# The end of a mixture of experts: first batch's sum and last norm moved to VectorE, and an earlier GpSimd drain

## The chip, the cores and the metric

The program runs on one core of one Trainium2 chip. The metric is the time of one execution on the device, in microseconds (us). Engines: TensorE (PE; PEld is its weight load), VectorE (DVE), ScalarE (ACT), GpSimd (POOL) and SyncE (SP). DMAs are issued from the queues of SP, ACT and POOL; those of POOL here are indirect (a table of row numbers says where each row goes).

## What is computed

A chain of layers over an input of 8 x 512 rows of 256 float32 values: differential attention, a two-layer local-attention transformer, diffusion attention, and a mixture of experts, each as `x = x + layernorm(layer(layernorm(x)))`. The change touches the mixture alone:

```
gates = softmax(xf @ gate_w); topw, topi = top_k(gates, 2); topw /= sum(topw)
h = gelu(_ln(einsum('td,edh->teh', xf, w1) + b1, ln1_g, ln1_b))
y = einsum('teh,ehd->ted', h, w2) + b2
out = _ln(einsum('ted,te->td', y, combine) + xf, ln_g, ln_b)
...
x = x + _layernorm(_L1_ffn_ref(_layernorm(x), ...))
```

Here `xf` is the normalised input of the layer, `combine` holds the two weights of each row, and `_ln` is a layer norm with gain and bias.

## The kernel before

The kernel is seven stages, one after the other; each is a block with one instruction list per engine and ends with a drain on every engine and a barrier (line 37, then the clearing of the stage's semaphores and a second barrier, lines 38 and 39). The order of all work is written out by hand; engines meet through semaphores.

The mixture is the last stage (`expert_mixture`). The input has B = 8 batches of 512 rows, NT = 4 tiles of P = 128 rows. Rows are scattered to a table in DRAM, sorted by expert: the first EARLY = 3 batches during the stage before (24 indirect DMAs from GpSimd at L3161), the other five in this one (40, at L3317). Then 71 blocks of 128 rows go through their expert, and the output `y` of each block is scattered by GpSimd (`send`, L3340) into `mixed`, a table in DRAM with two rows of results for each row of input. The buffers of `y` are HOLD = 4.

What follows is the end of the program, which the change rewrites. For each batch b:

- SP loads the 512 x 2 rows of results into `got[:, b % 3]` in one DMA of 1 MB (`load_results`, L3302), after all sends have landed. Load 1 waits for load 0, loads from 3 on wait for TensorE to be done with the buffer.
- ACT multiplies the results by their weights in place, four tiles for k = 0, then four for k = 1 (`weigh`, L3552).
- PE adds `h[b]` (the normalised input) and the two weighted results in PSUM by multiplying them with the identity (`sum_results`, L3497; a float32 matmul is two instructions, so eight for `h` and sixteen for `got`). The sums of batch b lie in `ps_z`, `ps_t`, `ps_h`, `ps_y` in turn.
- DVE takes statistics of the sum (`sum_stats`, L3735, L3739), POOL takes the inverse root (`root_of_sum`, L102 and L104), DVE scales by gain and bias (`scale_output`, L3747, L3752) and takes the statistics of the second norm (`output_stats`, L3759, L3765).
- POOL takes the root of that variance, the negative mean and their product (`root_of_output`, L102, L104, L3368, L3371), ACT applies the norm (`norm_output`, L3562), POOL adds the input (`add_input`, L3375), and ACT's queue stores the batch (`store`, L3568).

On DVE the statistics of batch s stand before the scaling of batch s - 1. On POOL a turn is: root of sum s, root of output s - 1, input of batch s - 2. SP waits at the end for all stores (L3310).

Of the kernel before, what the change touches and what calls it, by code (L numbers as in the profile page):

```python
# [109 lines left out]
def normalise(nc, dst, src, mv, rstd, t):  # L110

    return nc.vector.tensor_scalar(dst, src, mv[:, t, 0:1], rstd[:, t:t + 1], ALU.subtract, ALU.mult)  # L112
# [2817 lines left out]
def expert_mixture(nc, side, ident, x_dram, out_dram, sorted_dram, mixed_dram, w, con):  # L2930
# [238 lines left out]
    def run(following):  # L3169
# [63 lines left out]

        got_in, weighted, sum_psum = [signal(f"got_in{i}", 16) for i in range(3)], signal("weighted", 2), signal("sum_psum")
        sum_linked, out_linked, scaled_once, out_scaled = signal("sum_linked"), signal("out_linked"), signal("scaled_once"), signal("out_scaled")
        roots_sum, roots_out = InverseRoots(ctx, nc, "d_roots_sum", 1), InverseRoots(ctx, nc, "d_roots_out", 1)
# [3 lines left out]

        sums = lambda b, t: (ps_z, ps_t, ps_h, ps_y)[b % 4][t // 2][:, t % 2 * D:(t % 2 + 1) * D]
        biases = [(b1[:, :], w["b1"].rearrange("e h -> (e h)").partition_broadcast(P)),
# [6 lines left out]
        def _(sp):  # L3249
# [46 lines left out]
            def load_results(b):  # L3296
                if b >= 3:
                    sp.wait_ge(sum_psum.sem, sum_psum.at(b - 3, 1))
                elif b == 1:
                    sp.wait_ge(got_in[0].sem, got_in[0].at(1, 0))  # L3300
                lo = HOLD * P + 2 * b * N
                sp.dma_start(got[:, b % 3, :, :, :], mixed_dram[lo:lo + 2 * N, :].rearrange("(t p k) d -> p t k d", p=P, k=2))\  # L3302
                  .then_inc(got_in[b % 3].sem, 16)

# [8 lines left out]
        def _(pool):  # L3313
# [39 lines left out]
            for s in range(BLOCKS + 3):  # L3353
# [4 lines left out]
                if s + 2 < BLOCKS:  # L3358
                    find_goals(s + 2)

            def root_of_sum(b):
                roots_sum.step(pool, b, 0, rstd_sum[:, b % 2, :], mv_sum[:, b % 2, :, 1], EPS, neg_half[:, :])

            def root_of_output(b):
                if b >= 1:
                    pool.wait_ge(out_normed.sem, out_normed.at(b - 1, 1))
                roots_out.step(pool, b, 0, rstd_out[:, :], mv_out[:, :, 1], EPS, neg_half[:, :])
                nc.gpsimd.tensor_scalar(neg_mean[:, :], mv_out[:, :, 0], -1.0, None, ALU.mult).then_inc(mean_taken.sem, 1)  # L3368
                pool.wait_ge(mean_taken.sem, mean_taken.at(b, 1))
                pool.wait_ge(roots_out.ready.sem, roots_out.ready.at(b, 1))  # L3370
                nc.gpsimd.tensor_tensor(shift[:, :], neg_mean[:, :], rstd_out[:, :], ALU.mult).then_inc(shifted.sem, 1)  # L3371
# [6 lines left out]
            for s in range(B + 2):  # L3378
                if s < B:
                    root_of_sum(s)  # L3380
                if 0 <= s - 1 < B:
                    root_of_output(s - 1)
                if s >= 2:
                    add_input(s - 2)

        @block.tensor
        def _(pe):
# [98 lines left out]
            def sum_results(b):  # L3486
                if b >= 4:
                    pe.wait_ge(scaled_once.sem, scaled_once.at(b - 4, 1))
                elif b == 3:
                    pe.wait_ge(y_ready.sem, y_ready.at(BLOCKS, 0))  # L3490
                if b < EARLY:
                    pe.wait_ge(h_again.sem, h_again.at(b, 1))
                for k in range(-1, 2):
                    if k >= 0:
                        pe.wait_ge(weighted.sem, weighted.at(b, k + 1))
                    for t in range(NT):
                        last = nc.tensor.matmul(sums(b, t), ident[:, :], h[b][:, t, 1:D + 1] if k < 0 else got[:, b % 3, t, k, :],  # L3497
                                                start=k < 0 and t % 2 == 0, stop=k == 1 and t % 2 == 1)
                last.then_inc(sum_psum.sem, 1)

            for b in range(B):
                sum_results(b)

        @block.scalar
        def _(act):
# [60 lines left out]
            def store(b):  # L3566
                act.wait_ge(out_ready.sem, out_ready.at(b, 1))
                act.dma_start(out_v[b], last_norm[:, b % 2, :, :]).then_inc(stored[b % 2].sem, 16)  # L3568

            act.wait_ge(paired.sem, paired.at(LATE, 0))  # L3570
            for s in range(B + 4):
                if s < B:
                    weigh(s, 0)
                    weigh(s, 1)
                if 0 <= s - 3 < B:
                    norm_output(s - 3)
                if s >= 4:
                    store(s - 4)

        @block.vector  # L3580
        def _(dve):
# [138 lines left out]
            for s in range(BLOCKS + 4):  # L3720
# [6 lines left out]
                if 0 <= s // 16 - 1 < EARLY and s % 16 < NT:  # L3727
                    norm_again(s // 16 - 1, s % 16)

            def sum_stats(b):  # L3730
                dve.wait_ge(sum_psum.sem, sum_psum.at(b, 1))
                if b >= 1:
# [24 lines left out]
            def output_stats(b):  # L3757
# [8 lines left out]
                last.then_inc(roots_out.given.sem, 1)  # L3766

            for s in range(B + 1):
                if s < B:
                    sum_stats(s)  # L3770
                if s >= 1:
                    scale_output(s - 1)
                    output_stats(s - 1)

        own.close()
# [115 lines left out]
```

## Time and profile before

| | us |
|---|---|
| median of 3 runs | 4095.0 |
| lowest and highest | 4086.05, 4095.9 |
| profiled execution | 4087.91 |
| its span in the trace | 4086.2 |
| last scatter of expert outputs issued | 3987.7 |
| last batch's store issued | 4075.7 |

The rows below come from that one profiled execution; times count from the start of its span. In a row of a line of code, "L3752 DVE x4" is four instructions of line 3752 on VectorE; a name ending in q (POOLq, SPq) is the engine's sequencer, which handles waits, drains and DMA issues that are not counted as busy.

### The profile page before, as it was taken

What the parts mean: (1) busy time and instruction counts of PE and PEld (TensorE: products, weight loads), DVE (VectorE), ACT (ScalarE), POOL (GpSimd) and SP (SyncE); (2) the same over time, 40 slices, a digit from 0 to 9 for tenths busy, and PEclk for the clock granted to TensorE, in tenths of its full rate; (3) what the DMA queues carried; (4) which work ended last, traced back from release to release, by engine and by line L of the source; (5) the groups of instructions that cost most, each with busy time, mean ns of one, the idle gap of its engine ahead of it and who ended that gap; (6) DMA issues with size and microseconds to landing.
All of it is one profiled execution on the core that took longest, in us unless ns stands there. A gap on an engine that the chain in (4) does not pass through costs nothing. (4 is left out here: it accounts for less than half of the span.)

```text
span 4086.2 us, 60583 instructions
## 1 busy us (share of the span) xinstructions
PE 3670.1 (90%) x17456; PEld 2204.5 (54%) x17520; DVE 2378.0 (58%) x6515; ACT 1791.0 (44%) x4090; POOL 1643.1 (40%) x1890
## 2 busy tenths in 40 slices
PE   6999999999869999899899989988999999839994
PEld 3556555665535555555455555544555555536664
DVE  6677767777556665222566543336666666445556
ACT  2445544455425555211455551114555555304444
POOL 2343334343356766100666652321222221345564
PEclk8999999999889999999999999988999999759997
DMA  6656656575310110445011121223222222139883
GB/s 105 73 66 78 94 81 80 65 97 79 60 54 31 47 51 31 152 171 201 32 52 36 41 79 52 86 60 73 63 65 64 58 53 66 47 135 305 302 295 127
DMA packets 225475, 378.79 MB, mean 93 GB/s; under 512 B 39228, under 2 KB 156928, under 8 KB 218848
## 3 DMA queue, kind: packets, MB, share of 16 engines
q1 hardware_dynamic: 209360, 352.57, 36.6%
q0 software_dynamic: 6480, 17.77, 1.2%
q10 hardware_dynamic: 9408, 5.78, 0.5%
q8 instruction: 100, 1.64, 0.2%
q14 instruction: 127, 1.04, 0.1%
HBM read 171.21 MB, written 84.74 MB: 63 GB/s over the span
## 5 line engine op out<-in xcount | busy, mean ns | idle before, releaser
L758 DVE CUSTOM_DVE_ANT_0 a_ps<-a_ps,a_mask 128x128 f32<-128x128 f32 (+3 forms) x1024 | 479.8, 512 | 196.3 <-PE a_ps L513 178.0
L368 POOL TENSOR_SCALAR_AFFINE_SELECT a_probs_c<-a_probs_c 128x256 f32<-128x256 f32 (+1 forms) x384 | 187.1, 503 | 661.6 <-ACT a_probs_c L663 661.1
L2607 ACT ACTIVATE c_probsT<-c_ps 128x512 f32<-128x512 f32 x512 | 298.7, 601 | 342.5 <-PE c_ps L2420 332.1
L2750 DVE TENSOR_REDUCE c_neg_max<-c_ps 128x1 f32<-128x512 f32 x512 | 337.0, 683 | 151.1 <-PE c_ps L2408 149.8
L663 ACT ACTIVATE a_probs_c<-a_ps 128x512 f32<-128x512 f32 x640 | 344.9, 603 | 102.9 <-PE a_ps L531 69.6
L513 PE MATMUL a_ps<-a_packed_qk 65*128 65x128 f32 (+3 forms) x1024 | 338.1, 374 | 47.4 <-DVE a_maxima L758 26.1
L1117 POOL TENSOR_TENSOR w_probs<-w_probs,w_inv 128x1024 f32<-128x1024 f32 x128 | 242.3, 1893 | 335.2 <-DVE w_inv L1481 335.2
L549 PE MATMUL a_ps<-a_probs_c,a_v 128*64 128x512 f32 (+3 forms) x2048 | 311.6, 447 | 1.0 <-POOL a_probs_c L368 0.8
L531 PE MATMUL a_ps<-a_packed_qk 67*128 67x512 f32 (+3 forms) x1024 | 288.0, 344 | 3.4 <-DMA a_packed_qk<-a_max_half 3.3
L1372 ACT ACTIVATE w_probs<-w_ps_s,w_neg_max 128x256 f32<-128x256 f32 x512 | 236.0, 478 | 66.0 <-DVE w_neg_max L1476 65.3
L2408 PE MATMUL c_ps<-c_packed_qk 68*128 68x512 f32 x512 | 254.6, 503 | 10.4 <-DVE c_neg_max L2750 6.6
L1180 PE MATMUL w_ps_e<-w_wqk,w_hT 128*128 128x512 f32 x512 | 248.3, 610 | 14.6 <-ACT w_hT L1322 8.0
L513 PEld LDWEIGHTS a_ps<-a_packed_qk 65*128 65x128 f32 x1024 | 185.6, 193 | 111.4 <-DVE a_maxima L758 62.7
L1476 DVE TENSOR_REDUCE w_neg_max<-w_ps_s 128x4 f32<-128x1024 f32 x128 | 155.8, 1217 | 150.1 <-PE w_ps_s L1235 150.1
L2420 PE MATMUL c_ps<-c_packed_qk 70*128 70x512 f32 x512 | 217.2, 427 | 12.7 <-ACT c_probsT L2607 10.0
L1107 POOL TENSOR_TENSOR w_inv_norm<-w_inv_norm,w_neg_half 128x8 f32<-128x8 f32 x128 | 215.0, 1680 | 10.7
L531 PEld LDWEIGHTS a_ps<-a_packed_qk 67*128 67x128 f32 x1024 | 187.5, 191 | 58.8 <-issue 42.4
L549 PEld LDWEIGHTS a_ps<-a_probs_c,a_v 128*64 128x64 f32 x2048 | 129.3, 139 | 156.0 <-issue 141.9
L1778 ACT ACTIVATE f_gelu<-f_ps_g,f_b 128x512 f32<-128x512 f32 x80 | 55.0, 687 | 348.3 <-PE f_ps_g L1732 348.3
L671 ACT COPY a_sumsT<-a_ps 128x512 f32<-128x512 f32 x128 | 74.9, 585 | 228.4 <-PE a_ps L549 228.2
L1248 PE MATMUL w_ps_x<-ident,w_probs 128*128 128x128 f32 x896 | 148.7, 283 | 28.3 <-ACT w_probsT L1361 17.4
L1751 PE MATMUL f_ps_y<-f_w,f_gated 128*128 128x256 f32 (+1 forms) x768 | 171.5, 381 | 0.0
(412 smaller groups left out, 7844.4 us busy)
## 6 DMA issues: line engine op xcount, KB each, us to landing
a_packed_qk<-a_halves SPq DMA_DIRECT2D x512, 128.0 KB, 4.6
d_w<-in_L_ffn_second SPq DMA_DIRECT2D x71, 516.0 KB, 4.9
d_w<-in_L_ffn_first SPq DMA_DIRECT2D x71, 512.0 KB
rows_dram<-f_zeros SPq DMA_DIRECT2D x8, 4128.0 KB, 16.1
c_packed_qk<-c_halves SPq DMA_DIRECT2D x256, 128.0 KB, 2.4
w_v<-w_v_next SPq DMA_DIRECT2D x16, 1024.0 KB, 4.6
d_rows<-rows_dram SPq DMA_DIRECT2D x71, 129.0 KB
f_y_res<-y_dram SPq DMA_DIRECT2D x16, 512.0 KB, 3.9
```

Source lines behind the costliest of these rows:

```text
L513: last = nc.tensor.matmul(out[:, n * keys:(n + 1) * keys], packed_qk[0:K_ALL + 1, 0, slot, m, i * P:(i + 1) * P], packed_qk[0:K_ALL + 1, 1 ...
L531: last = nc.tensor.matmul(ps_again[u % 3][:, at:at + cols], packed_qk[0:K_ALL + 3, 1, slot, m, c * P:(c + 1) * P], packed_qk[0:K_ALL + 3, ...
L549: last = nc.tensor.matmul(ps_o[64 * m:64 * (m + 1), c * P:N], v[:, c, hd, :], probs_of(hd, k)[:, at:at + N - c * P], start=c == 0, stop=c ...
L663: nc.scalar.activation(probs_of(hd, k), ps_again[u % 3][:, :], ACT.Exp, scale=DH ** -0.5)\
L758: last = nc.vector.tensor_tensor_reduce(tile, tile, mask[:, (NT - 1 - i) * P:], 1.0, -3e38, ALU.add, ALU.max, accum_out=maxima_of[:, hd // ...
L1117: nc.gpsimd.tensor_tensor(rows, rows, inv[:, s % SETS, :].unsqueeze(2).to_broadcast([P, 4, W]), ALU.mult).then_inc(weights_ready.sem, 1)
L1180: last = nc.tensor.matmul(out, hT[:, k, t * P:(t + 1) * P], right, start=k == 0, stop=k == KD - 1)
L1372: last = nc.scalar.activation(probs[:, s % SETS, r, i, :], ps_s[s % 2][:, r, i * W:(i + 1) * W], ACT.Exp, bias=neg_max[:, s % SETS, at:at ...
L2408: nc.tensor.matmul(bank("s", s)[:, :], packed_qk[0:K_ALL, 0, hd, i * P:(i + 1) * P], packed_qk[0:K_ALL, 1, hd, :], start=True, stop=True). ...
L2420: nc.tensor.matmul(ps_again[u % 2][:, :], packed_qk[0:K_ALL + 2, 1, hd, c * P:(c + 1) * P], packed_qk[0:K_ALL + 2, 0, hd, :], start=True, ...
L2607: nc.scalar.activation(probsT[:, q % 2, r, :], ps_again[u % 2][:, :], ACT.Exp).then_inc(exp_done.sem, 1)
L2750: nc.vector.tensor_reduce(neg_max[:, g % 2, 0, s % GS:s % GS + 1], bank("s", s)[:, :], AX.X, ALU.max, negate=True).then_inc(max_ready.sem, 1)
```

## The change

The numbers of lines below are those of the kernel before where it is spoken of, and shift by 3 to 52 in the changed kernel. There are four edits.

1. Batch 0's results are loaded as two DMAs of 512 KB: tiles 0 and 1 on SP's queue, tiles 2 and 3 on ACT's queue, after the same waits. SP's load 1 now waits for the first half only. Eight DVE instructions (`add_first`) multiply by the weight and add into `h[0]` in SBUF; DVE's `sum_stats` and `scale_output` of batch 0 read `h[0]`. ACT and PE skip batch 0.
2. PE's sums begin with batch 1; batch 4 no longer waits for batch 0's PSUM. SP's load 3 waits for `add_first` and not for PE.
3. For the last batch POOL stops after the root; DVE does the norm and adds the input (`finish_last`), and ACT's queue stores.
4. `nc.gpsimd.drain()` stands between POOL's last send and its first root of the output part, in addition to the drain at the stage's end.

```diff
-        sums = lambda b, t: (ps_z, ps_t, ps_h, ps_y)[b % 4][t // 2][:, t % 2 * D:(t % 2 + 1) * D]
+        sums = lambda b, t: h[0][:, t, 1:D + 1] if b == 0 else (ps_z, ps_t, ps_h, ps_y)[b % 4][t // 2][:, t % 2 * D:(t % 2 + 1) * D]
...
             def load_results(b):
-                if b >= 3:
-                    sp.wait_ge(sum_psum.sem, sum_psum.at(b - 3, 1))
+                if b == 3:
+                    sp.wait_ge(first_added.sem, 2)
+                elif b > 3:
+                    sp.wait_ge(sum_psum.sem, sum_psum.at(b - 4, 1))
                 elif b == 1:
                     sp.wait_ge(got_in[0].sem, got_in[0].at(1, 0))
                 lo = HOLD * P + 2 * b * N
-                sp.dma_start(got[:, b % 3, :, :, :], mixed_dram[lo:lo + 2 * N, :].rearrange("(t p k) d -> p t k d", p=P, k=2))\
-                  .then_inc(got_in[b % 3].sem, 16)
+                results = mixed_dram[lo:lo + 2 * N, :].rearrange("(t p k) d -> p t k d", p=P, k=2)
+                parts = slice(0, NT // 2) if b == 0 else slice(0, NT)
+                sp.dma_start(got[:, b % 3, parts, :, :], results[:, parts, :, :]).then_inc(got_in[b % 3].sem, 16)
...
+            nc.gpsimd.drain()
...
                 roots_out.step(pool, b, 0, rstd_out[:, :], mv_out[:, :, 1], EPS, neg_half[:, :])
+                if b == B - 1:
+                    return
...
-                if s >= 2:
+                if 0 <= s - 2 < B - 1:
                     add_input(s - 2)
...
             def sum_results(b):
-                if b >= 4:
+                if b >= 5:
                     pe.wait_ge(scaled_once.sem, scaled_once.at(b - 4, 1))
...
-            for b in range(B):
+            for b in range(1, B):
                 sum_results(b)
...
+            for i in range(HOLD):
+                act.wait_ge(y_stored[i].sem, y_stored[i].at((BLOCKS - 1 - i) // HOLD, 16))
+            act.dma_start(got[:, 0, NT // 2:NT, :, :],
+                          mixed_dram[HOLD * P:HOLD * P + 2 * N, :].rearrange("(t p k) d -> p t k d", p=P, k=2)[:, NT // 2:NT, :, :])\
+               .then_inc(first_half.sem, 16)
             act.wait_ge(paired.sem, paired.at(LATE, 0))
             for s in range(B + 4):
-                if s < B:
+                if 0 < s < B:
...
+            def add_first():
+                dve.wait_ge(got_in[0].sem, got_in[0].at(0, 16))
+                for k in range(2):
+                    for t in range(NT):
+                        if k == 0 and t == NT // 2:
+                            dve.wait_ge(first_half.sem, 16)
+                        last = nc.vector.scalar_tensor_tensor(h[0][:, t, 1:D + 1], got[:, 0, t, k, :], pair[:, 0, k, t:t + 1],
+                                                              h[0][:, t, 1:D + 1], ALU.mult, ALU.add)
+                    last.then_inc(first_added.sem, 1)
+                    dve.wait_ge(first_added.sem, k + 1)
...
+            def finish_last(b):
+                roots_out.wait(dve, b, 0)
+                dve.wait_ge(stored[b % 2].sem, stored[b % 2].at(b // 2, 0))
+                for t in range(NT):
+                    last = normalise(nc, last_norm[:, b % 2, t, :], yn[:, b % 2, t, :], mv_out, rstd_out, t)
+                last.then_inc(last_normed.sem, 1)
+                dve.wait_ge(last_normed.sem, 1)
+                nc.vector.tensor_tensor(last_norm[:, b % 2, :, :], last_norm[:, b % 2, :, :], x[b][:, :, :], ALU.add)\
+                  .then_inc(last_ready.sem, 1)
...
+            add_first()
             for s in range(B + 1):
```

DVE, from the last expert output to the scaling of batch 0. Before, the first statistics read PE's sum in `ps_z`:

```order
L3710 TENSOR_TENSOR d_y<-d_ps_y,d_b 128x256
L3735 BN_STATS d_stats_out<-d_ps_z 128x6 x4
L3739 BN_AGGR d_mv_sum<-d_stats_out 128x2 x4
L3735 BN_STATS d_stats_out<-d_ps_t 128x6 x4
L3739 BN_AGGR d_mv_sum<-d_stats_out 128x2 x4
L3747 SCALAR_TENSOR_TENSOR d_yn<-d_ps_z,d_mv_sum,d_ln_g 128x256 x4
```

In the changed kernel, the same stretch:

```order
L3730 TENSOR_TENSOR d_y<-d_ps_y,d_b 128x256
L3756 SCALAR_TENSOR_TENSOR d_h<-d_got,d_pair,d_h 128x256 x8
L3767 BN_STATS d_stats_out<-d_h 128x6 x4
L3771 BN_AGGR d_mv_sum<-d_stats_out 128x2 x4
L3767 BN_STATS d_stats_out<-d_ps_t 128x6 x4
L3771 BN_AGGR d_mv_sum<-d_stats_out 128x2 x4
L3779 SCALAR_TENSOR_TENSOR d_yn<-d_h,d_mv_sum,d_ln_g 128x256 x4
```

Eight instructions on `h` have come in ahead of batch 0's statistics; the statistics of batch 1, from PE's `ps_t`, still stand between them and the scaling of batch 0.

POOL, from the root of the last sum to the end of its list. Before (`d_handed` is the input of the last batch, `d_x` that of the one before it):

```order
L102 TENSOR_SCALAR d_rstd_out<-d_mv_out 128x4
L104 TENSOR_TENSOR d_rstd_out<-d_rstd_out,d_neg_half 128x4
L3368 TENSOR_SCALAR d_neg_mean<-d_mv_out 128x4
L3371 TENSOR_TENSOR d_shift<-d_neg_mean,d_rstd_out 128x4
L3375 TENSOR_TENSOR d_last_norm<-d_last_norm,d_x 128x1024
L3375 TENSOR_TENSOR d_last_norm<-d_last_norm,d_handed 128x1024
L37 UNCONDITIONAL_BRANCH
```

In the changed kernel:

```order
L102 TENSOR_SCALAR d_rstd_out<-d_mv_out 128x4
L104 TENSOR_TENSOR d_rstd_out<-d_rstd_out,d_neg_half 128x4
L3386 TENSOR_TENSOR d_last_norm<-d_last_norm,d_x 128x1024
L37 UNCONDITIONAL_BRANCH
L38 ISA
```

The mean, the shift and the sum of the last batch are gone; the sum of the batch before it now stands directly behind the last root. The drains are not among these rows.

## Rows read from the trace of the kernel before

**Rows 1.** Chain of waits from 3985 us: start, us, engine, tile, line, count.

```profile
3987.68 2.36 DMA mixed_dram<-d_y,d_goal
...
3990.19 5.39 DMA d_got<-mixed_dram
...
3995.66 1.71 ACT d_got L3552 x4
...
3997.42 6.42 PE d_ps_z L3497 x16
4003.84 5.20 PE d_ps_t L3497 x24
...
4009.06 1.44 DVE d_stats_out L3735 x4
...
4012.47 1.69 DVE d_yn L3752 x4
...
4063.28 3.79 DVE d_yn L3752 x4
...
4069.41 1.04 POOL d_rstd_out L104
...
4071.05 2.29 POOL d_last_norm L3375
4073.35 2.30 POOLq L37
```

**Rows 2.** Stretches: us, busy PE, PEld, DVE, ACT, POOL (count), granted clock, DMA, GB/s.

```profile
3988.60:3992.60 4.00, 0.00 (x0) 0.00 (x0) 0.00 (x0) 0.00 (x0) 0.03 (x1) 1.00 0.35 82
3997.40:4002.90 5.50, 5.48 (x13) 4.41 (x14) 0.00 (x0) 3.46 (x9) 0.00 (x0) 0.50 0.97 365
4002.90:4009.10 6.20, 6.20 (x31) 5.44 (x30) 1.84 (x9) 4.72 (x13) 1.28 (x2) 1.00 0.47 172
4009.00:4069.00 60.00, 33.88 (x145) 27.85 (x143) 58.78 (x184) 30.88 (x68) 35.58 (x48) 0.85 0.37 123
```

**Rows 3.** The stores' line, L3568 (512 KB each): from issue to landing.

```profile
DMA to landing us min/median/max: 2.9/2.9/5.3
```

**Rows 4.** Line 37, last stage's end: duration ns min/median/max, first and last start.

```profile
L37 POOLq EVENT_SEMAPHORE  x2: 17/17/17, 4084.8 to 4084.9; - x2
...
L37 POOLq DRAIN  x1: 11597/11597/11597, 4073.2 to 4073.2; - x1
...
L37 SPq DRAIN  x1: 7/7/7, 4078.8 to 4078.8; - x1
```

**Rows 5.** Line 37 at the end of the diffusion stage, the same view.

```profile
L37 POOLq DRAIN  x1: 2023/2023/2023, 3586.6 to 3586.6; - x1
```

**Rows 6.** Groups of POOL's indirect DMAs: count | busy us, mean ns | idle before.

```profile
L3340 POOL DMA_INDIRECT mixed_dram<-d_y,d_goal x71 | 77.0, 1085 | 61.4 <-DVE d_y L3710 61.4
L3317 POOL DMA_INDIRECT rows_dram<-d_h,d_place x32 | 31.8, 995 | 11.4 <-issue 8.7 <-DVE d_place L3633 2.3 <-DVE d_mv_in L3020 0.3
L3161 POOL DMA_INDIRECT rows_dram<-c_halves,d_place x16 | 15.9, 994 | 28.5 <-DVE d_place L3153 24.4 <-issue 4.1
L3317 POOL DMA_INDIRECT rows_dram<-d_h_first,d_place x8 | 7.9, 988 | 4.5 <-DVE d_place L3633 2.3 <-issue 2.1
L3161 POOL DMA_INDIRECT rows_dram<-c_qsq,d_place x8 | 7.7, 959 | 8.5 <-DVE d_place L3153 6.4 <-issue 2.1
```

**Rows 7.** Waits from 3980 us: who waited for whom: total us, times, longest.

```profile
POOL d_rstd_sum L102 <- DVE d_mv_sum L3739: 21.1, 2, 17.3
```

**Rows 8.** DVE's timeline at the end of diffusion: start, us, instructions, idle before.

```profile
3586.49 1.38 DVE L112 TENSOR_SCALAR c_handed<-c_h,c_mv,c_rstd 128x256 f32<-128x256 f32 x4 [1.59 <-POOL c_rstd L104]
3587.91 1.23 DVE L2914 TENSOR_TENSOR d_handed<-c_x_res,c_handed 128x1024 f32<-128x1024 f32 x1
```

**Rows 9.** Timeline of 2611 to 2615 us in the second FFN stage, DVE and POOL.

```profile
2611.42 3.57 DVE L112 TENSOR_SCALAR f_hn<-f_shifted,f_mv,f_rstd 128x256 f32<-128x256 f32 x4 [1.93 <-POOL f_rstd L104]
2611.50 3.02 POOL L2036 MEMSET c_packed_qk<- 32x1024 f32 x3
```

More of the change, by code:

```diff
@@ L3234, in run @@
         got_in, weighted, sum_psum = [signal(f"got_in{i}", 16) for i in range(3)], signal("weighted", 2), signal("sum_psum")
+        first_half, first_added = signal("first_half", 16), signal("first_added", 2)
+        last_normed, last_ready = signal("last_normed"), signal("last_ready")
         sum_linked, out_linked, scaled_once, out_scaled = signal("sum_linked"), signal("out_linked"), signal("scaled_once"), signal("out_scaled")
@@ L3494, in sum_results @@
                     if k >= 0:
-                        pe.wait_ge(weighted.sem, weighted.at(b, k + 1))
+                        pe.wait_ge(weighted.sem, weighted.at(b - 1, k + 1))
                     for t in range(NT):
@@ L3566, in store @@
             def store(b):
-                act.wait_ge(out_ready.sem, out_ready.at(b, 1))
+                if b < B - 1:
+                    act.wait_ge(out_ready.sem, out_ready.at(b, 1))
+                else:
+                    act.wait_ge(last_ready.sem, 1)
                 act.dma_start(out_v[b], last_norm[:, b % 2, :, :]).then_inc(stored[b % 2].sem, 16)
+            for i in range(HOLD):
[3 more added lines that the diff above has]
+               .then_inc(first_half.sem, 16)
             act.wait_ge(paired.sem, paired.at(LATE, 0))
             for s in range(B + 4):
-                if s < B:
+                if 0 < s < B:
                     weigh(s, 0)
                     weigh(s, 1)
-                if 0 <= s - 3 < B:
+                if 0 <= s - 3 < B - 1:
                     norm_output(s - 3)
@@ L3728, in _ @@
                     norm_again(s // 16 - 1, s % 16)
+            def add_first():
[8 more added lines that the diff above has]
+                    dve.wait_ge(first_added.sem, k + 1)
             def sum_stats(b):
-                dve.wait_ge(sum_psum.sem, sum_psum.at(b, 1))
+                if b:
+                    dve.wait_ge(sum_psum.sem, sum_psum.at(b - 1, 1))
                 if b >= 1:
@@ L3773, in _ @@
                     output_stats(s - 1)
+            finish_last(B - 1)
         own.close()
```

## Prediction

> **What bounds the kernel now.** All edits lie in the last stage, the mixture of experts, behind its 71 blocks; so the last 100 us are read, first the chain of waits, then the stretches, then what each engine does at the end of the program. The reader is to see three limits, one behind the other.
>
> First a chain of single steps: the last scatter of expert outputs lands at 3990.0, the first batch's 1 MB load takes 5.39 us, ACT weighs it, TensorE sums it in 6.42 us and the second batch in 5.20 us, and at 4009.06 VectorE takes up the second batch [rows 1]. TensorE had been idle from 3988.6 at the latest, its clock still granted in full; when it began at 3997.42 the clock was at 0.50, the lower of its two levels (1.2 GHz), the first 13 matmuls took 5.48 us, and only then did it rise to 1.00 [rows 2].
>
> Then VectorE alone: from 4009 to 4069 it is busy 58.78 of 60 us [rows 2]. Whatever reaches it sooner than 4009 gains nothing as long as the second batch's sum doesn't come sooner.
>
> Last the tail. The root on GpSimd that follows VectorE's last statistics ends at 4070.45; then come the mean and shift on GpSimd, ScalarE's norm, and GpSimd's sum, which ends at 4075.65 [rows 1]. The store is issued there, takes 2.9 us to land [rows 3], and SyncE, which waits for it, stands at its drain at 4078.8. But GpSimd's own drain runs 11.6 us from 4073.2, to 4084.8 [rows 4]. So GpSimd's drain ends the program, 6.0 us behind the store, and from there to the end of the span at 4086.2 there are 1.4 us of barrier and clearing.
>
> **What the drain pays for.** Of the 11.6 us, 2.4 lie under the last sum; 9.15 are its own. The stage before it, diffusion, has a drain of 2.02 us [rows 5] that begins with GpSimd idle. Diffusion issues 16 + 8 = 24 indirect DMAs from GpSimd, the mixture 32 + 8 + 71 = 111 [rows 6]. 2.02 / 24 is 84 ns, 9.15 / 111 is 82 ns: the drain costs some 83 ns for each indirect DMA issued since the drain before it. A charge for all 135 issued so far would be 68 ns each here, which doesn't fit the 84.
>
> **The change part by part.**
>
> *GpSimd drained early.* The new drain stands behind the last send, issued at 3987.68 [rows 1]. If it waits for the send's landing at 3990.0, it ends at 3990.0 + 9.2 = 3999.2. Behind it on GpSimd stands the root of the first batch's variance; everything on GpSimd after that follows VectorE. GpSimd is idle there for 17.3 us now [rows 7]. In the new kernel VectorE has the first batch at 3995.6, adds eight times (four of the same kind take 1.69 us [rows 1], so 3.4) and takes statistics (1.44 and a little): about 4001. So the drain is hidden by the loads and adds. VectorE needs the root when it takes up the second batch near 4009; the root itself takes some 1.4 us (1.04 of it the power [rows 1]), so the drain may end as late as 4007.6 at no cost. If it were exposed it would cost what it exceeds that by. The drain at the end then has no indirect DMA to account for, and the end is set by SyncE's wait: 4078.8 and 0.1 for the barrier instead of 4084.8, **-5.9 us**. Bounds: 0 if the early drain relieves nothing, -5.9 if it relieves all; I take the full one, since the two drains fit one price per DMA to 2%.
>
> *First batch on VectorE, two half loads.* Removed: ScalarE's eight activations and TensorE's 24 matmuls for batch 0. Added: eight VectorE instructions and one DMA issue on ScalarE's queue, ahead of its wait for weights, where ScalarE has nothing to do until a load lands. VectorE's statistics of batch 0 move from 4003.9 to about 4000, but the next thing on VectorE is the second batch's statistics, ahead of any further work on batch 0. So the term is the move of the second batch's sum. Its load is issued when the first half has landed. That half takes between 2.9 us (512 KB alone, the store's row [rows 3]) and 5.39 us (1 MB in flight [rows 1]); since both halves are in the air together, 1 MB is the nearer row and I take 5.39. The second load then lands as now, near 4001.0, ScalarE weighs the first half of the weights for 1.71 us [rows 1], and TensorE begins at 4002.75 after 14 us of idling, so again at half clock: 16 matmuls in 6.42 us, as batch 0 took after idling [rows 1], end 4009.17. Now it is 4003.84 + 5.20 = 4009.04. The cold start simply moves from batch 0 to batch 1: **+0.1 us**. Bounds: -2.4 (first half in 2.9 us) and +0.5 (clock low for all 16: 16 x 0.42 = 6.7 us).
>
> Here a rule speaks against the half loads. The Trainium skill (DMA: Bandwidth & Descriptors, Issuing engines are not separate DMA queues) says that transfers issued from several engines run on the same 16 DMA engines and interleave, and that only issue time is saved. By it the first half lands with the whole, at 3995.6; by the row of a lone 512 KB it lands at 3993.1, and the sum would be 2.5 us better. No stretch of this trace has two loads of one stage on two queues, so it is not shown here.
>
> The later batches follow. Batch 3's load is released by VectorE's adds, earlier than now; batch 4's TensorE wait goes. Both had slack, since VectorE is the bound; nothing is counted.
>
> *Last norm and sum on VectorE.* Removed from the path behind the root at 4070.45: mean, shift, four activations and a GpSimd sum, to 4075.65: 5.2 us. Added: four normalisations and one sum, which in the stage before take 1.38 and 1.23 us [rows 8], together 2.65. But the sum of batch 6 stays on GpSimd right behind that root (2.3 us [rows 1]), at the same moment. In the FFN stage four such normalisations took 3.57 us while GpSimd filled a tile [rows 9], and in this stage four VectorE instructions with two SBUF inputs took 3.79 us instead of 1.69 late in the tail, where GpSimd sums batch 5 [rows 1]. So I let them queue: 4070.5 + 2.3 + 1.4 + 1.2 = 4075.45, **-0.2 us**. Bounds: -0.2, and -1.5 if only the last sum waits.
>
> VectorE's writes also wait for the store of batch 5, which left that buffer; it is issued before VectorE's last statistics begin and lands 2.9 us later, so it is down by then.
>
> **Sum.** -5.9 + 0.1 - 0.2 = -6.0 us. The profiled execution took 4087.9 us (span 4086.2): 4081.9, span 4080.2. The runs shown have their median at 4095.0, 7 us above the profiled one, so the forecast on that scale is **4089.0 us**.
>
> **The rivals.**
>
> *A, the forecast.* The end is set by the last store; gain 6.0, 4089.0.
>
> *B, the last drain keeps its price.* The 83 ns may not be paid off by an earlier drain, or 9.15 us may belong to the program's end. Against it: diffusion's drain has the same price per DMA in the middle of the program [rows 5, 6]. Then the last drain starts behind GpSimd's sum of batch 6, at 4072.8 instead of 4075.65, and ends at 4081.95: gain 2.8, 4092.2.
>
> *C, the second batch does come sooner.* If the first half lands in 2.9 us, everything on VectorE moves by 2.4: gain 8.5, 4086.5; with free normalisations 4085.2. For it: each half is half the bytes. Against it: both share the engines.
>
> *D, slower: TensorE stays at half clock.* It idles 14 us instead of 9. At 0.42 us a matmul [rows 2] 24 of them take 10.1 us a batch against some 7.7 of VectorE's, 2.4 us lost with each. It eats up the 6.0 us when the clock stays low through the fourth batch that TensorE sums, near 4040; low through all seven it ends 10 us behind the kernel before: 4105. Against it: after 9 us of idling, 5.5 us of matmuls brought the clock back [rows 2].
>
> **How the numbers follow.** A 0.70, B 0.14, C 0.12, D 0.04. A measurement of this kernel can tell about 0.3% from no change, 12.3 us. No case reaches that by itself: the best of all bounds is 5.9 + 1.5 + 2.4 = 9.8. But the three times shown are spread over 9.85 us, from 4086.05 to 4095.9, with the profiled one at 4087.9, so a median of few runs can fall 7 to 9 us from another of the same kernel. If that of the changed kernel falls at the low end, A reads 4087 - 6 = 4081, which is 0.34% under 4095.0. I give that not quite one chance in three: faster by over 0.3% is 0.29 x (A and C, 0.82), 0.24; slower 0.03, from D; within 0.3% 0.73. The range goes from 4079, A and C at the low end of the spread, to 4093, B at its median.
>
> **What would show it.** Right: a long GpSimd drain of 9 us between 3988 and 4000, and one under 0.5 us at the end; SyncE's wait for the store the last thing before the barrier; VectorE idle from about 4001 to 4009, waiting for TensorE; 16 slow matmuls for the second batch; normalisations stretched by GpSimd's sum. Wrong: the last drain still near 9 us (B); VectorE taking up the second batch before 4008 (C), or the clock at 0.50 past 4012 (D); a GpSimd root that VectorE waits for near 4001 to 4010, which would mean that the early drain is not hidden.

## The result and the profile after

In 13 runs each, the kernel before has its median at 4090.24 us and the changed one at 4079.62 us; the ratio is 0.9972, with an interval from 0.9963 to 0.9981. That is 11.4 us less, between 7.8 and 15.1. The profiled execution took 4070.01 us (span 4068.3), 17.9 us less than that of before.

Not all of the 17.9 us are the change's. The last send is issued at 3987.68 us in the trace of before and at 3977.76 in that of after, and the code ahead of it is the same. In the thirteen executions here that have that same code ahead of it, it is issued anywhere between 3976.87 and 4001.77 us. So all comparisons below count from the last send, and split what follows into three parts that add up to the tail: **take-up**, until VectorE takes up the second batch; **chain**, from there to VectorE's last aggregation of statistics; **end**, from there to the end of the span.

| us | take-up | chain | end | tail |
|---|---|---|---|---|
| before | 21.38 | 59.86 | 17.27 | 98.51 |
| after | 19.81 | 59.86 | 10.83 | 90.50 |
| difference | -1.57 | 0.00 | -6.44 | -8.01 |
| predicted | +0.1 | 0 | -6.1 | -6.0 |

First the chain of waits of the changed kernel (start, us, engine, tile, line, count), which answers to [rows 1]:

```profile
3977.76 2.37 DMA mixed_dram<-d_y,d_goal
3980.28 4.84 DMA d_got<-mixed_dram
3985.13 5.37 DMA d_got<-mixed_dram
3990.59 1.71 ACT d_got L3563 x4
3992.34 5.20 PE d_ps_t L3508 x16
3997.57 1.44 DVE d_stats_out L3767 x4
...
4051.80 3.79 DVE d_yn L3784 x4
...
4057.88 1.09 POOLq L37
4059.00 3.41 DVE d_last_norm L112 x4
4062.43 1.23 DVE d_last_norm L3808
```

The chain now goes through two loads, as forecast: the half batch and, issued when it has landed, the second batch. Batch 0 is no longer in it. TensorE's first 16 matmuls on weighted results took 5.20 us, not 6.42.

Then the stretches around them (us, busy time of PE, PEld, DVE, ACT and POOL with counts, granted clock, DMA share, GB/s), beside [rows 2]:

```profile
3988.00:3992.30 4.30, 0.00 (x0) 0.00 (x0) 2.31 (x10) 1.72 (x5) 1.28 (x2) 0.50 1.05 402
3992.30:3995.30 3.00, 2.96 (x7) 2.43 (x8) 0.00 (x0) 3.00 (x8) 0.00 (x0) 0.50 1.00 367
3995.30:3997.60 2.30, 2.30 (x12) 2.02 (x12) 0.03 (x1) 2.30 (x7) 0.00 (x0) 0.99 0.01 2
```

TensorE is idle in the first row and starts at half clock in the second, 1.2 GHz, as forecast. But the clock is back 3.0 us after the start; before it took 5.5 us [rows 2]. Seven matmuls were slow, not thirteen.

The early drain's line (engine, operation, count: duration ns min/median/max, first and last start), then line 37 at the end of the last stage, beside [rows 4]:

```profile
L3368 POOLq DRAIN  x1: 10332/10332/10332, 3977.5 to 3977.5; - x1
```

```profile
L37 POOLq EVENT_SEMAPHORE  x2: 17/17/17, 4066.9 to 4067.0; - x2
...
L37 POOLq DRAIN  x1: 3456/3456/3456, 4057.9 to 4057.9; - x1
...
L37 SPq DRAIN  x1: 7/7/7, 4066.8 to 4066.8; - x1
```

The early drain ends at 3987.86, 10.1 us behind the send. The last drain begins in the queue at 4057.88, behind the root and GpSimd's last sum, and ends at 4061.34; the sum ends at 4061.27 (below), so under 0.1 us is its own. SyncE's wait for the store, at 4066.8, is the last thing ahead of the barrier. Two rows of the waits (who waited for whom: total us, times, longest) show what hides the early drain, and what VectorE now does early in the stage; the first answers to [rows 7]:

```profile
POOL d_rstd_sum L102 <- DVE d_mv_sum L3771: 19.5, 2, 11.9
...
DVE d_stats_out L3767 <- PE d_ps_t L3508: 7.2, 1, 7.2
```

GpSimd is free of the drain 2.7 us before the first root begins at 3990.57, so the drain costs nothing. VectorE, with batch 0 added and its statistics taken by 3990.4, idles 7.2 us for TensorE. Last the timeline of the end (start, us, engine, line, instruction, count, idle time before), which answers to the last lines of [rows 1] and to [rows 8, 9]:

```profile
4057.92 1.04 POOL L104 TENSOR_TENSOR d_rstd_out<-d_rstd_out,d_neg_half 128x4 f32<-128x4 f32 x1
4058.93 2.34 POOL L3386 TENSOR_TENSOR d_last_norm<-d_last_norm,d_x 128x1024 f32<-128x1024 f32 x1
4059.00 3.40 DVE L112 TENSOR_SCALAR d_last_norm<-d_yn,d_mv_out,d_rstd_out 128x256 f32<-128x256 f32 x4 [1.57 <-POOL d_rstd_out L104]
```

VectorE's four normalisations take 3.40 us beside GpSimd's sum, where four alone took 1.38 [rows 8].

### The profile page after: what moved, and what is told of

Same layout as the page of the kernel before. It is cut to its first block and busy times, and to the rows that moved or that the text cites. A ratio compares the mean times of both kernels' runs of the same rounds, so it can differ in the third digit from the quotient of the medians.

```text
span 4068.3 us, 60536 instructions
## 1 busy us (share of the span) xinstructions
PE 3661.3 (90%) x17432; PEld 2197.6 (54%) x17496; DVE 2387.7 (59%) x6528; ACT 1787.0 (44%) x4078; POOL 1640.8 (40%) x1887
## 5 line engine op out<-in xcount | busy, mean ns | idle before, releaser
L1248 PE MATMUL w_ps_x<-ident,w_probs 128*128 128x128 f32 x896 | 148.0, 282 | 29.0 <-ACT w_probsT L1361 17.5
```

## The experiments

Each run is judged by its tail in one profiled execution; the timed comparisons, where there are any, have intervals of some 6 us to either side and can't tell the parts apart. Differences are to the changed kernel unless said otherwise.

| us | take-up | chain | end | tail | timed ratio to before, interval |
|---|---|---|---|---|---|
| early drain alone | 20.43 | 59.87 | 11.31 | 91.61 | 0.9991, 0.9974 to 1.0008 |
| without the early drain | 20.11 | 59.91 | 14.42 | 94.44 | 0.9978, 0.9963 to 0.9992 |
| without the last norm | 20.62 | 59.92 | 11.35 | 91.89 | 0.9977, 0.9961 to 0.9992 |
| without the first batch | 21.53 | 59.89 | 10.82 | 92.24 | 0.9968, 0.9952 to 0.9985 |
| whole first load | 21.15 | 59.88 | 10.84 | 91.87 | |
| TensorE kept at work | 18.09 | 59.88 | 10.82 | 88.79 | |
| early scaling | 19.95 | 57.81 | 10.83 | 88.59 | |
| sum of batch 6 first | 20.08 | 61.93 | 8.81 | 90.82 | |
| two drains | 20.47 | 59.85 | 10.84 | 91.16 | |
| scaling first | 20.36 | 56.47 | 10.82 | 87.65 | |
| sum of batch 6 on VectorE | 20.16 | 59.87 | 9.62 | 89.65 | |
| the three together | 18.46 | 56.49 | 9.63 | 84.58 | 0.9976, 0.9961 to 0.9990 |

**The parts one by one.** First the early drain alone, as the one edit to the kernel before:

```diff
+            nc.gpsimd.drain()
+
             def root_of_sum(b):
```

> The kernel before with the early GpSimd drain as its only edit. The tail is the time from the issue of the last send to the end of the span: 98.5 us in the kernel before, 90.5 in the changed one. Theory (a drain costs 82 ns for each indirect DMA since the drain before it, and pays that off): the early drain runs 9.1 us behind the last send's 0.96 us, the drain at the end has nothing left, the store of the last batch ends the program, tail 98.5 - 5.9 = 92.6, ratio 0.9986. Rival (the price belongs to the program's end): the last drain stays 9 us behind GpSimd's last sum, tail 98.5, ratio 1.000. Second rival (the timed gain of 11.4 us is all in the drain): ratio 0.997.

The end part falls from 17.27 to 11.31 us, 5.96 less: the term as forecast. Line 37 of this run (columns as above):

```profile
L37 POOLq DRAIN  x1: 2512/2512/2512, 4070.4 to 4070.4; - x1
L37 SPq DRAIN  x1: 7/7/7, 4076.1 to 4076.1; - x1
```

The last drain now lies under the last sum, and SyncE's store ends the program. The tail is 1.0 us shorter than expected, nearly all of it in the take-up, where this kernel computes as before: its clock rose 4.0 us after TensorE began, 16 matmuls took 5.68 us instead of 6.42, and the first load took 5.18 instead of 5.39. That was the first sign that the cold start isn't of one size.

The reverse, the changed kernel with that line taken out:

> The changed kernel without its early drain. Theory: the drain at the end pays 9.1 us for 111 indirect DMAs, but starts behind GpSimd's sum of batch 6 and no longer behind that of batch 7; VectorE's last statistics end 79.7 us after the last send's issue as in the changed kernel, so 79.7 + 3.8 + 9.15 + 1.35 = 94.0 us of tail, 3.5 more than the changed kernel, ratio to the kernel before 0.9989. Rival (the drain at the end is short once the work on GpSimd ends sooner, whatever was drained): tail 90.5, ratio 0.9980 or lower.

```profile
L37 POOLq DRAIN  x1: 12544/12544/12544, 4072.8 to 4072.8; - x1
L37 SPq DRAIN  x1: 7/7/7, 4081.8 to 4081.8; - x1
```

The drain is back at the end, where it holds the program 3.5 us beyond SyncE; the end part grows by 3.6. It isn't 6.0 because GpSimd has no last sum to do in this kernel and comes to its drain sooner.

The other two parts, each put back as in the kernel before:

```diff
# without the last norm on VectorE
-                if 0 <= s - 2 < B - 1:
+                if s >= 2:
                     add_input(s - 2)
...
-            finish_last(B - 1)
# without the first batch on VectorE
-            for b in range(1, B):
+            for b in range(B):
...
-            add_first()
...
```

> The changed kernel with the last norm and sum back on ScalarE and GpSimd. Theory (the move is worth little, as GpSimd's sum of batch 6 blocks VectorE's first normalisation): 9.9 us from VectorE's last statistics to SyncE's drain as in the kernel before instead of 9.4, tail 91.0, ratio to the kernel before 0.9982. Rival (the move off the chain is worth the work it removes, 5.2 us against 2.65): tail 93.0, ratio 0.9987.

> The changed kernel with batch 0 summed by TensorE from one 1 MB load, as before; drain and last norm as changed. Theory (the second batch's sum comes 1.6 us sooner in the changed kernel, 0.5 from the half load and about 1 from when the clock rises): VectorE takes up the second batch 21.4 us after the last send instead of 19.8, tail 92.1, ratio 0.9984. Rival (the clock's rise was chance, the half load alone counts): tail 91.0, ratio 0.9982. Rival (VectorE's adds relieve more than the second batch's sum): tail 94 or more, ratio 0.9989.

The last norm is worth 0.5 us (11.35 to 10.83 with the rest in place; 11.31 to 10.82 without the first batch). Without the first batch's part the take-up is 21.53 us, 1.7 longer. In its chain of waits, the first load and TensorE's first 16 matmuls:

```profile
3994.74 5.22 DMA d_got<-mixed_dram
...
4001.80 6.73 PE d_ps_z L3502 x16
```

Both are longer than in the changed kernel: 5.22 against 4.84, and 6.73 against 5.20. But the run with the early drain alone has the same loads and the same code on TensorE there, and its take-up is 20.43 us. So how much of the 1.7 us belongs to the first batch's part can't be read from this one execution, though it came out near the theory's 21.4.

**The half load.** The first batch in one load again, still added by VectorE:

```diff
-                parts = slice(0, NT // 2) if b == 0 else slice(0, NT)
+                parts = slice(0, NT)
...
-            act.dma_start(got[:, 0, NT // 2:NT, :, :],
...
-                            dve.wait_ge(first_half.sem, 16)
```

> The changed kernel, but the first batch comes in one 1 MB load on SyncE's queue again, as in the kernel before; VectorE still adds it. Theory (each half is down earlier than a whole batch): the first landing moves back from about 7.3 us behind the last send to 7.8, as in the kernel before and in the variant without the half loads; the second load and all behind it moves with it, so the stretch from the last send to VectorE's second batch grows by 0.5 us, but for what TensorE's clock does. Rival (the earlier landings of the halves were scatter): the landing stays at 7.3 us and nothing moves. Rival from the other side (two queues disturb each other): the whole load lands in under 4.8 us.

```profile
4004.28 5.08 DMA d_got<-mixed_dram
4009.38 5.37 DMA d_got<-mixed_dram
...
4016.59 6.31 PE d_ps_t L3508 x16
```

The batch lands 7.61 us behind the send. Over all runs the whole batch lands at 7.61 to 7.92 (four executions) and the first half at 7.18 to 7.45 (ten): no overlap, 0.45 us apart in the mean. The second half lands at 7.63 to 7.89, with the whole. So the halves do bring a little, but of the 2.5 us that a lone 512 KB would have brought [rows 3] only a fifth. The Trainium skill (DMA: Bandwidth & Descriptors, Issuing engines are not separate DMA queues) says that transfers of several issuing engines interleave on the same DMA engines; but for that fifth, the landings agree. The rest of this run's longer take-up is TensorE's 6.31 us: with VectorE adding batch 0, too, the cold start can be as slow as before.

**The cold start.** To see whether TensorE's clock is worth anything there, TensorE was given work in its idle time:

```diff
+            WARM = 31
...
+                    if b == 1 and k == 0:
+                        for n in range(WARM):
+                            nc.tensor.matmul(ps_z[n % 2][:, 0:D], ident[:, :], h[1][:, n % NT, 1:D + 1], start=True, stop=True)
```

> The changed kernel with 31 more matmuls on TensorE, of which no result is used, between the residual's 8 matmuls of the second batch and the wait for that batch's weights: work for TensorE in the time in which it idled. Theory (the 16 matmuls of the second batch are slow because TensorE idled ahead of them): the clock rises while the added matmuls run, the 16 take 3.5 us (0.216 each) instead of 5.2, and VectorE takes up the second batch 18.1 to 18.3 us behind the last send instead of 19.8; the end moves by the same 1.5 to 1.7 us, tail 88.9. Rival (what comes late is the data, and TensorE's clock is of no account): the 16 matmuls follow the weights as before and VectorE takes the batch up at 19.8. Rival on the other side: the added matmuls still run when the weights are there, and the batch comes later than 19.8.

The chain of waits (each of the 31 stands as two in the trace), and the stretch of the 16 matmuls:

```profile
3997.48 13.41 PE d_ps_z L3509 x62
...
4010.93 3.73 PE d_ps_t L3513 x16
```

```profile
4010.90:4014.70 3.80, 3.77 (x17) 3.34 (x18) 0.01 (x1) 3.80 (x10) 0.00 (x0) 1.00 0.77 290
```

The theory held: the clock stays at 1.00, the 16 take 3.73 us, the take-up is 18.09 and the tail 88.79 us (88.9 expected). Of the 1.72 us of take-up, 1.47 are the matmuls; the rest was there before them, since ScalarE began to weigh some 0.25 us sooner. So the slow matmuls ahead of the second batch are paid for in full.

**The idle time on VectorE.** With batch 0 added, VectorE waits 7.2 us for TensorE. An order that fills the wait:

```diff
-            for s in range(B + 1):
+            sum_stats(0)
+            for b in range(2):
+                scale_output(b)
+                output_stats(b)
+                sum_stats(b + 1)
+            for s in range(3, B + 1):
...
```

> The changed kernel with VectorE's order altered at the start of its stage: statistics of batch 0, then scaling and output statistics of batch 0, then statistics of batch 1, scaling of batch 1, statistics of batch 2, and from there on as before. Theory (VectorE idles 7.2 us between batch 0's statistics and TensorE's second batch, with nothing to do only because its order puts the second batch first): the scaling and output statistics of batch 0, about 3.2 us, move into that idle stretch, and the chain from the second batch's take-up to VectorE's last aggregate falls from 59.9 to 56.7 us; tail 87.3. Rival (the root of batch 0 on GpSimd, behind the 10.3 us drain, comes too late): batch 0's scaling starts only at 14 us behind the send and delays the second batch's statistics; chain plus take-up gain under 1 us. Rival (GpSimd's work or the batches' loads become the bound): VectorE waits more at later batches and the gain is given back.

The chain fell by 2.05 us, not 3.2. VectorE's timeline shows why:

```profile
4004.95 1.67 DVE L3779 SCALAR_TENSOR_TENSOR d_yn<-d_h,d_mv_sum,d_ln_g 128x256 f32<-128x256 f32 x4 [1.60 <-POOL d_rstd_sum L104]
...
4014.12 1.66 DVE L3779 SCALAR_TENSOR_TENSOR d_yn<-d_ps_t,d_mv_sum,d_ln_g 128x256 f32<-128x256 f32 x4 [1.59 <-POOL d_rstd_sum L104]
...
4022.72 1.43 DVE L3767 BATCH_NORM_STATS2 d_stats_out<-d_ps_y 128x6 f32<-128x256 f32 x4 [1.65 <-POOL d_rstd_sum L104]
```

Scaling and output statistics of batch 0 moved, together 5.2 us (the expectation's 3.2 was too small), but the later two waits for GpSimd's root, 1.59 and 1.65 us, are new: 5.2 - 3.2 = 2.0. Each root had lain under other work of VectorE. An order that keeps it there:

```diff
-            for s in range(B + 1):
+            sum_stats(0)
+            scale_output(0)
+            sum_stats(1)
+            output_stats(0)
+            scale_output(1)
+            sum_stats(2)
+            output_stats(1)
+            for s in range(3, B + 1):
...
```

> The changed kernel with VectorE's order altered in three places: scaling of batch 0 ahead of the statistics of batch 1, and scaling of batch 1 ahead of the statistics of batch 2, with the output statistics of the batch before in the place of each. In this order each root on GpSimd lies under four statistics of VectorE. Theory (the earlier attempt at this lost 1.7 us at each of two roots that VectorE then waited for): the 3.4 us of batch 0's scaling go into the time in which VectorE waits for TensorE, no wait comes in their place, and VectorE's last aggregate comes 3.4 us sooner relative to the take-up of the second batch: 56.5 us behind it instead of 59.9, tail 87.1. Rival (a wait for a root or for TensorE's third batch takes the place): 57.5 to 59.9.

```profile
4012.24 1.67 DVE L3779 SCALAR_TENSOR_TENSOR d_yn<-d_h,d_mv_sum,d_ln_g 128x256 f32<-128x256 f32 x4 [1.60 <-POOL d_rstd_sum L104]
...
4021.76 1.63 DVE L3779 SCALAR_TENSOR_TENSOR d_yn<-d_ps_t,d_mv_sum,d_ln_g 128x256 f32<-128x256 f32 x4
```

The second scaling waits for nothing, and the chain is 56.47 us, as expected.

**GpSimd's last sum.** The sum of batch 6 stretches VectorE's last normalisations. Put ahead of the last root:

```diff
+                if s == B:
+                    add_input(s - 2)
                 if 0 <= s - 1 < B:
                     root_of_output(s - 1)
-                if 0 <= s - 2 < B - 1:
+                if 0 <= s - 2 < B - 2:
```

> The changed kernel with GpSimd's last two steps exchanged: the sum of batch 6 ahead of the root of batch 7 instead of behind it. Theory (VectorE's last four normalisations are stretched by GpSimd's sum running at the same moment): with the sum gone from that moment they take 1.4 to 1.6 us together instead of 3.4, and the end part, from VectorE's last aggregate to the end, falls from 10.8 to 8.8 us. Rival (the sum of batch 6 isn't ready in time: it waits for ScalarE's norm of that batch and holds up the root behind it): the root starts later by up to 2.3 us and the end part stays at 10.8 or grows. Rival (the stretch isn't from GpSimd): the four still take 3.4.

```profile
4073.13 5.86 DVE L3786 SCALAR_TENSOR_TENSOR d_yn<-d_yn,d_rstd_sum,d_ln_b 128x256 f32<-128x256 f32 x4
...
4073.64 5.06 POOL L3386 TENSOR_TENSOR d_last_norm<-d_last_norm,d_x 128x1024 f32<-128x1024 f32 x2
...
4082.41 1.38 DVE L112 TENSOR_SCALAR d_last_norm<-d_yn,d_mv_out,d_rstd_out 128x256 f32<-128x256 f32 x4 [1.56 <-POOL d_rstd_out L104]
```

The normalisations are free (1.38) and the end part is 8.81, as expected; but the two sums now run back to back beside VectorE's last scaling, which takes 5.86 us instead of 3.79, and the chain is 2.07 longer. The stall moved; nothing was won. The Trainium skill (SBUF — State Buffer, SBUF: two separate sides) tells of one pair of ports for which VectorE and GpSimd hold each other off for whole instructions. The trace agrees: each of these sums holds up VectorE's last scaling or its normalisations by some 2.0 us. It isn't 2.0 us at every place, though. In the middle of the chain of the changed kernel, the sum first meets the scaling that reads TensorE's sums in PSUM:

```profile
4013.00 1.63 DVE L3779 SCALAR_TENSOR_TENSOR d_yn<-d_ps_h,d_mv_sum,d_ln_g 128x256 f32<-128x256 f32 x4
4013.46 2.37 POOL L3386 TENSOR_TENSOR d_last_norm<-d_last_norm,d_x 128x1024 f32<-128x1024 f32 x1
4014.67 2.62 DVE L3784 SCALAR_TENSOR_TENSOR d_yn<-d_yn,d_rstd_sum,d_ln_b 128x256 f32<-128x256 f32 x4
```

That scaling takes 1.63 us, against 1.55 where no sum runs; only the second one, whose tensors all lie in SBUF, is stretched, from 1.68 to 2.62. There the sum costs about 1 us. No run here put batch 6's sum at such a place. Instead it was given to VectorE, in its wait for the root, and taken from GpSimd:

```diff
-                if 0 <= s - 2 < B - 1:
+                if 0 <= s - 2 < B - 2:
                     add_input(s - 2)
...
             def finish_last(b):
+                dve.wait_ge(out_normed.sem, out_normed.at(b - 1, 1))
+                nc.vector.tensor_tensor(last_norm[:, (b - 1) % 2, :, :], last_norm[:, (b - 1) % 2, :, :], x[b - 1][:, :, :], ALU.add)\
+                  .then_inc(sixth_ready.sem, 1)
                 roots_out.wait(dve, b, 0)
```

> The changed kernel with the sum of batch 6 on VectorE, behind its last statistics, in the time in which it waits for GpSimd's last root; GpSimd then runs no sum beside VectorE's last two steps. Theory (GpSimd's sum costs VectorE some 2.0 us wherever it runs beside two-input work or normalisations, and VectorE has 1.4 us free at the root): the sum takes 1.23 us and hides in that wait, the four last normalisations take 1.4 us, and the end part falls from 10.8 to 8.8 us with no stretch elsewhere: tail 88.5. Rival (batch 6's norm on ScalarE isn't ready there): VectorE waits ahead of the sum and the end part stays above 10. Rival (VectorE's sum delays GpSimd's root in the same way): the root, 1.4 us now, takes about 1.2 us longer and the end part is 10.

```profile
4079.64 1.19 DVE L3805 TENSOR_TENSOR d_last_norm<-d_last_norm,d_x 128x1024 f32<-128x1024 f32 x1
4079.91 1.01 POOL L102 TENSOR_SCALAR d_rstd_out<-d_mv_out 128x4 f32<-128x4 f32 x1 [2.71 <-DVE d_mv_out L3799]
```

The normalisations take 1.38 us again, but the root's first step, 0.23 us alone, takes 1.01: it ends when VectorE's sum does. The end part is 9.62, between the theory's 8.8 and the rival's 10; a net gain of 1.2.

**What the drain counts.** One more drain behind the 40 indirect DMAs ahead of the blocks:

> The changed kernel with one more GpSimd drain in the middle of the mixture, behind the 32 + 8 indirect DMAs that scatter the rows and their places and ahead of the blocks, whose 71 indirect DMAs follow. Theory (a drain costs some 83 ns for each indirect DMA issued on GpSimd since the drain before it): the added drain takes about 40 x 83 ns = 3.3 us, and the early drain behind the last send falls from 10.3 to about 0.96 + 71 x 0.083 = 6.9 us. Rival (the price belongs to the place, behind the last send, or to all that the program has issued so far): the early drain still takes 10.3 us, and the added one has a price that doesn't go with 40. The end part stays at 10.8 us by both.

The added drain's line, the early drain's, and SyncE's first load that waits for those 40 to land:

```profile
L3357 POOLq DRAIN  x1: 20499/20499/20499, 3652.9 to 3652.9; - x1
```

```profile
L3370 POOLq DRAIN  x1: 7052/7052/7052, 3982.4 to 3982.4; - x1
```

```profile
3672.49 1.44 SPq L3271 DMA_DIRECT2D d_rows<-rows_dram  x2
```

The early drain fell by 10.332 - 7.052 = 3.28 us for 40 DMAs, 82 ns each: the price per DMA since the last drain holds. The added drain itself missed the 3.3 us by far. It stood in the queue while a dozen scatters were still to run; from the last one's end at 3667.86 to its own at 3673.44 are 5.6 us. It ends 1 us after SyncE could issue the load that waits for the landings, so it may have waited for them as well; that wasn't tested apart.

**All three together**: TensorE's added work, the second order, and the sum on VectorE.

> The changed kernel with three edits together: the 31 added matmuls whose results aren't used, ahead of the second batch's weights; the order of VectorE in which the scaling of a batch goes ahead of the next statistics for the first batches; and the sum of batch 6 on VectorE in the wait for the last root. Theory (the three take away different waits and add): 1.7 us from the second batch's earlier take-up, 3.4 from the scaling in the idle stretch, 2.0 from the normalisations at the end; tail 83.4 us, 15 us less than the kernel before, ratio about 0.996. Rival (one covers the other: with the second batch sooner there is less idle time to fill, or TensorE's third batch isn't there in time): tail 85 to 87.

The chain of waits at the start:

```profile
3979.39 4.68 DMA d_got<-mixed_dram
3984.09 5.59 DMA d_got<-mixed_dram
3989.76 1.71 ACT d_got L3568 x4
3991.52 3.72 PE d_ps_t L3513 x16
3995.24 5.18 PE d_ps_h L3513 x24
4000.42 5.20 PE d_ps_y L3513 x24
4005.64 1.44 DVE d_stats_out L3774 x4
```

The tail is 84.58 us, 13.9 less than before and 5.9 less than after. The edits add up: the 1.2 us above the expected 83.4 are 0.8 of the root held up and 0.4 of take-up (the second load took 5.59 us here). TensorE's batches now stand in the chain until 4005.6, so a still earlier take-up would probably gain little; that was not tried. Timed, its 12 runs have their median at 4077.25 us (4088.83 for the kernel before), a ratio of 0.9976 with an interval that can't tell it from the changed kernel's 0.9972.

## Why the prediction was right or wrong

*The drain*: right, in size and reason. -5.9 forecast, -5.96 measured alone; 82 ns for each DMA, shown by taking 40 of them out of it. The early drain ended 10.1 us behind the send, which fits the send's own 0.96 us and the price of 9.1; it didn't begin to pay only at the landing, which would have made it 11.5. It was hidden all the same. Rival B is out: the price doesn't stay at the end. B's own sum was right: with the early drain taken out, the end part is 2.85 us shorter than before (2.8 forecast).

*The last norm*: right in its mechanism, small in size: -0.5 for -0.2. The queueing on GpSimd's sum was there; the normalisations need 3.40 us beside it, where the working added 2.3 and 1.4 us.

*The first batch*: **the term that failed**, +0.1 forecast, -1.6 in the profiled execution. Both inputs were taken from one row each. The half load was given the whole batch's 5.39 us and took 4.84. The 16 cold matmuls were given the 6.42 us of [rows 1] and took 5.20. With the second load at 5.37 us in the place of 24 matmuls at 5.20, that makes the -1.6. "The cold start simply moves from batch 0 to batch 1" was right, but its size isn't fixed: the clock rose 3.0 to 4.5 us after TensorE began in eight executions with halves, 4.0 to 6.1 in three with batch 0 on TensorE, 5.3 with a whole first load. The stretch at the lower clock was 13.7 us in each of the eight and 10.2 in each of the three (17.1 with the whole load); what differed within a group was when it began, 3.3 to 5.5 us behind the last send, with TensorE idle from 0.9 us behind it. Averaged over the eight and the three, the take-up is 20.2 us with the halves and 21.1 with batch 0 on TensorE: some -0.9 for the term, still outside "+0.1", well inside its bounds (-2.4 to +0.5). The Trainium skill (TensorE: Matmul & The Clock Gate, What's actually happening) says that the number of slow matmuls differs from run to run of one kernel. No kernel has two traces here, but the three runs with the same code on TensorE at that place agree: 13 slow matmuls in the kernel before [rows 2], 9 with the early drain alone, 14 without the first batch's part. So a part of the -1.6 us of the changed kernel, with its 7, seems to be luck of that execution. What sets the moment at which the clock falls was not settled here.

*The rivals*: C's time (gain 8.5) came nearest to the 8.0 of the tail, and its sign was there: 19.81 us behind the send is 4007.5 on the scale of before, ahead of the 4008 named. But it came only in part by C's reason; the early half brought 0.5 of its 2.4 us. D is out: the clock was back 17.5 us behind the send.

*The time*: 4089.0 was 9.4 us above the 4079.6 measured. Of these, 4.8 are the scale: 4095.0 was a median of three runs, and thirteen gave 4090.24. 2.0 are the tail (8.0 for 6.0). The remaining 2.6 are in no part that the traces show: the timed gain by the medians is 10.6 us, the tail's 8.0. The interval's lower end, 7.8, allows that the tail is all of it; what else there may be stays open. That it is scatter fits the experiments: by the timed ratios, the version with the shortest tail of all gains less (9.8 us) than the one without the first batch's part (13.1). That the time still fell inside the range, close to its lower end of 4079, is owed to the room left there for the scale and for C, not to the sum. And a second step failed: 0.3%, or 12.3 us, was taken as the least that can be told from no change, which gave "within 0.3%" its 0.73. The interval of 13 runs reaches 3.7 us to either side, so they told 0.28% from nothing, and would have told the forecast 6.0 us, too.

## What to carry to other kernels

Look at what the last engine does after its last useful instruction: a drain that accounts for indirect DMAs can be paid earlier, beside other work, and its price is read from two drains of the same trace. A cold start's length differed between executions of the same code; take it from several, or give the engine work in the gap. A stall between VectorE and GpSimd moves with the instruction, and its size depends on what it meets; look at both timelines before moving it.

## What the runs showed of the hardware that was not expected

Taking up work after idling, TensorE got its full clock back between 3.0 and 6.1 us from its start in twelve executions of nearly the same code, and had it throughout the take-up in the two in which it was kept at work ahead of that. Of two halves of a load issued on two queues, the first landed 0.45 us ahead of the whole and the second with it. And VectorE's two-input sum holds up a GpSimd instruction on 4 columns, from 0.23 to 1.01 us, as GpSimd's sum holds up VectorE's; beside VectorE's scaling out of PSUM the same GpSimd sum costs almost nothing (1.63 us instead of 1.55).
